# Attention block: second launches of maxima behind the fourth score, and other places for a launch, a variance's read and sum, and a transpose

## The chip, the cores and the metric

The kernel runs on one core of one Trainium2 chip. The metric is device time in microseconds (us) of the whole program, median over runs. The core has five engines with a queue each: PE (TensorE, matmuls), DVE (VectorE), ACT (ScalarE), POOL (GpSimd) and SP (SyncE, which here issues all DMAs). They run side by side and wait for each other by semaphores.

## The reference

One transformer block over 16 images of 256 channels and 32x32 pixels, that is 1024 tokens of 256 values, 8 heads of 32:

```python
res = layernorm(x_tok, norm_w, norm_b)
q, k, v = ...                                   # per head, with biases
qk = einsum('bshd,bthd->bhst', q, k) / sqrt(C)
attn = softmax(qk, axis=-1)
o = einsum('bhst,bthd->bshd', attn, v)
o = einsum('bshd,hdc->bsc', o, O_W) + O_b + x_tok
m = layernorm(o, ln2_w, ln2_b)
out = gelu(m @ W1.T + b1) @ W2.T + b2 + o
```

All of it is in f32 at the interface. The softmax needs each query's maximum before its exponentials are taken, so the scores are computed twice: once roughly for the maxima, once exactly for the exponentials.

## The kernel before, in words

The work of an image is a step of 32 slots (`step(b, par)`, written once for each engine). Image n's attention runs in step n; the tail of image n-1 (output projection O, second layernorm, MLP: W1, W2), the V projection and the first maxima of image n+1, and the first layernorm and QK projections of image n+2 are spread over the same 32 slots. Steps 1 to 13 hold all of this; step 0 has no MLP, step 14 no layernorm for a later image, step 15 nothing of a next image, and a short last step holds the tail of image 15 alone. In the trace step 7 begins at 1061.5 us and step 8 at 1198.1 us.

A slot holds four exact scores (`scores_for_exp`, one 128x512 tile for each of four heads, into the two banks of `scores_t`, tile `scores_t` in the trace). ACT takes the exponential of each into the ring `expo` (4 places); the score after next needs the bank, so it waits for the exponential. Two slots later PE multiplies these by V (`times_v`, tile `pv`), and POOL adds the tiles for the softmax's sum (`add_tile`, `exp_sum`); a place of the ring is free again when both are done.

The maxima: 43 launches for an image (`scores_for_max`, tile `scores_q`). A launch is three rough scores into the three banks of `scores_q`; DVE reduces all three at once (`take_max`, L642, tile `maxima`). There is one set of these banks, so a launch waits until the reduction of the launch before has ended. 11 of the 32 slots have two launches (`TWO_LAUNCHES`). PE's order in a slot is: scores 0 and 1, launch 1, `pv`, score 2, the first half of the slot's task, launch 2 if there is one, score 3, the second half of the task, further tasks. In the slot that follows one with two launches, `pv` stands ahead of launch 1 (`after_two`).

The tasks of each slot stand in the table `SCHEDULE`: V0..V3, O0..O3, W1_*, W2_*, QK0..QK7 are projections, SUMu the softmax's sums, MEAN and VAR the layernorms' sums over channels, NM the transpose of a finished set of maxima (`q_max`, joined on DVE by `join_max` in the slots of `JOINS`). All tasks write the two banks of `aux_ps` in turn; a task waits until the one before the last has been read. NM's result is scaled by DVE (`make_shift`, tile `shift`) and stored by SP as a row of `q_stack` (`load_shift`), which the first score of the next half image needs. `READ_AFTER` says behind which of the four exponentials ACT reads a task's result (behind the last where nothing stands), `PAIR_SUMS` in which slot POOL adds two halves ahead of a MEAN or VAR, `NORMALISE` where DVE multiplies by the inverse deviation. Every engine works in the order in which its own `step` is written; nothing is reordered at run time.

The lines that the trace names: every matmul is issued by the helper at L787 (L819 is the transpose), L560 is the exponential, L642 the reduction of maxima, L361 POOL's tile sum, L347 POOL's sum of halves, L624 the normalisation, L671 the sum into `y`, L385 the DMA of the shift.

Of the kernel before, what the change touches and what calls it, by code (L numbers as in the profile page):

```python
# [46 lines left out]
}  # L47

TWO_LAUNCHES = (0, 2, 5, 7, 13, 15, 18, 21, 24, 27, 29)
FIRST_TWO_LAUNCHES = (0, 2, 4, 5, 6, 7, 8, 10, 13, 15, 18, 21, 24, 27, 29)  # L50

AFTER_EXP = {11: ["z_hi0"], 13: ["z_hi1"], 5: ["square1_0"], 6: ["square1_1"], 12: ["square2_0"], 14: ["square2_1"]}
READ_AFTER = {"VAR1_0": 2, "QK5": 2, "QK6": 3}
PAIR_SUMS = {0: [("mean", 1, 0), ("mean", 1, 1)],
             8: [("square", 1, 0), ("square", 1, 1), ("mean", 2, 0), ("mean", 2, 1)],
             12: [("square", 2, 0)], 13: [("square", 2, 1)]}
NORMALISE = {11: (1, 0), 12: (1, 1), 17: (2, 0), 19: (2, 1)}
NORMALISE_FIRST = {11}
Z_LO = {11: 0, 12: 1}
GELU = {23}  # L60
DVE_HI = {3, 4}
JOINS = {13: 1, 29: 0}

LAYERNORM_PART = {1: "ln1", 2: "mlp"}
LN1 = ["MEAN1_0", "MEAN1_1", "VAR1_0", "VAR1_1"] + [f"QK{i}" for i in range(8)]
# [19 lines left out]
def build(nc, x, q_w, q_b, k_w, k_b, v_w, v_b, o_w, o_b, norm_w, norm_b, ln2_w, ln2_b, w1, b1, w2, b2, out):  # L85
# [9 lines left out]
    A_UNITS = HEADS * KT * HALVES  # L95
    LAUNCHES = -(-A_UNITS // BANKS_Q)
    LAUNCHES_0 = -(-A_UNITS // (GROUPS * BANKS_Q))
    AHEAD = LAUNCHES_0 + 3 + len([t for t in TWO_LAUNCHES if t >= 29])
    STACK = 3 * D
    SCALE = float(C) ** -0.5 / W_SCALE ** 2  # L100
    STACK_DMAS = 6 * COL_TILES
# [2 lines left out]
    def unit_of(s):  # L104
        return s // KT
# [6 lines left out]
    def has(b, part):  # L112
        if not isinstance(b, int):
            return True
        return {"mlp": b >= 1, "tail": b >= 1, "attend": b < B, "next": b + 1 < B, "ln1": b + 2 < B}[part]
# [12 lines left out]
    def is_first(b):  # L128
        return isinstance(b, int) and b == 0
# [12 lines left out]
    def tasks(b):  # L142
        return [t for s in range(SLOTS) for t in slot_tasks(b, s)]

    def slot_launches(b, s):

        two = FIRST_TWO_LAUNCHES if is_first(b) else TWO_LAUNCHES
        first = (LAUNCHES_0 if is_first(b) else LAUNCHES * b + AHEAD) + s + len([t for t in two if t < s])
        mine = [divmod(first + i, LAUNCHES) for i in range(2 if s in two else 1)]
        return [(n, i) for n, i in mine if n < B]  # L150

    FULL = len(tasks(1))
    assert SLOTS + len(TWO_LAUNCHES) == LAUNCHES
    assert [slot_launches(b, s)[0] for b in (0, 1) for s in (13, 29)] == [(1, 0), (1, LAUNCHES_0), (2, 0), (2, LAUNCHES_0)]
    assert slot_launches(1, 0) == [(1, AHEAD), (1, AHEAD + 1)]

    def aux_before(b):
# [15 lines left out]
    with ExitStack() as ctx:  # L173
# [129 lines left out]
        def unit_of_max(u):  # L303

            g, rest = divmod(u, A_UNITS // GROUPS)
            rest, j = divmod(rest, COL_TILES)
            t, kh = divmod(rest, HALVES)
            return g, j, t, kh
# [167 lines left out]
        def _(act):  # L476
# [110 lines left out]
            def step(b, par):  # L587
                for s in range(SLOTS):
                    names = slot_tasks(b, s)
                    for j in range(COL_TILES):  # L590
# [7 lines left out]
                        for task in names:  # L598
                            if READ_AFTER.get(task, COL_TILES - 1) == j:
                                read_aux(task, b, par)  # L600
# [10 lines left out]
        def _(dve):  # L611
# [89 lines left out]
            def step(b, par):  # L701
                for s in range(SLOTS):
                    names = slot_tasks(b, s)
                    launches = slot_launches(b, s)
                    group = JOINS.get(s)
                    if group == 0 and has(b, "next"):
# [78 lines left out]
        def _(pe):  # L785
# [72 lines left out]
            def scores_for_max(n, par, i):  # L858

                g = unit_of_max(units(i)[-1])[0]  # L860
                pe.wait_ge(hi_ready, 8 * n + 4 * (g + 1))
                at_least(pe, max_ready, LAUNCHES * n + i)
                for bank, u in enumerate(units(i)):
                    g, j, t, kh = unit_of_max(u)
                    last = mm(scores_q[:, bank, :], parts[par][0][0][cols[j], g, t * P:(t + 1) * P],
                              parts[par][1][0][cols[j], g, half[kh]], True, True)
                last.then_inc(scores_q_ready, 1)

            def scores_for_exp(b, s, j):

                u, t = unit_of(s), s % KT
                g, h = u // HALVES, u % HALVES
                if s == j == 0 and is_first(b):
                    pe.wait_ge(shift_unit_ready, 1)
                if s % (SLOTS // GROUPS) == 0 and j == 0:
                    pe.wait_ge(stack_loaded[g], 16 * STACK_DMAS * (b + 1))
                    pe.wait_ge(shift_loaded[g], 16 * (b + 1))
                i = COL_TILES * s + j
                at_least(pe, exp_ready, COL_TILES * SLOTS * b + i - BANKS_T + 1)
                mm(scores_t[:, i % BANKS_T, :], k_stack[0:STACK + 1, g * COL_TILES + j, t * P:(t + 1) * P],  # L880
                   q_stack[0:STACK + 1, g * COL_TILES + j, half[h]], True, True).then_inc(scores_t_ready, 1)
# [58 lines left out]
            def step(b, par):  # L940
                for s in range(SLOTS):
                    names = slot_tasks(b, s)
                    sums = 1 if names and names[0].startswith("SUM") else 0
                    launches = slot_launches(b, s)
                    split = (aux_parts(task, b, image_of(task, b)) for task in names[:1 - sums])
                    split = next(split, iter(()))
                    after_two = (s - 1) % SLOTS in (FIRST_TWO_LAUNCHES if is_first(b) else TWO_LAUNCHES)
                    after_gelu = s - 1 in GELU
                    for j in (0, 1):
                        if has(b, "attend"):  # L950
                            scores_for_exp(b, s, j)
                    if after_two:
                        late_times_v(b, par, s)
                    for n, i in launches[:1]:
                        scores_for_max(n, n % 2, i)
                    if not after_two:
                        late_times_v(b, par, s)
                    if after_gelu:
                        for _ in split:
                            pass  # L960
                        for task in names[1:]:
                            aux_task(task, b, image_of(task, b))
                    if has(b, "attend"):
                        scores_for_exp(b, s, 2)
                    if s in GELU:
                        for _ in split:
                            pass
                    next(split, None)
                    for n, i in launches[1:]:
                        scores_for_max(n, n % 2, i)  # L970
                    if has(b, "attend"):
                        scores_for_exp(b, s, 3)
                    for _ in split:
                        pass
                    if not after_gelu:
                        for task in names[1 - sums:]:
                            aux_task(task, b, image_of(task, b))
# [29 lines left out]
```

## Time and profile before

| what | value |
|---|---|
| median of three runs | 2328.24 us (2327.11 to 2328.32) |
| the profiled execution | 2328.34 us, span 2326.4 us |
| PE busy | 2179.3 us (94%), 12240 matmuls |
| POOL busy | 1844.1 us (79%) |
| DVE busy | 1733.4 us (75%) |
| ACT busy | 1534.5 us (66%) |
| maxima's reductions (L642) | 1200.1 us busy, 688 of them, mean 1744 ns |
| PE idle ahead of scores, mostly for exponentials | 63.3 us |
| PE idle ahead of launches, mostly for reductions | 50.0 us |

Busy time is the time in which an instruction of the engine ran; span is from the first to the last instruction. Matmuls are pipelined, so a matmul of 0.39 us is followed by the next after some 0.22 us; what a step of PE costs is therefore read from start to start. In the timeline a row `x3` is three instructions merged, and the bracket at its end is the idle time of the engine ahead of it and what ended it. A pause that is shorter than the modelled tail of the matmul before it does not show in a bracket, only in the starts. Steps 2 to 13 repeat each other to some nanoseconds, so step 7 stands for them.

### The profile page before, as it was taken

How to read it: one execution, taken by the hardware profiler on the slowest of the kernel's cores; microseconds unless marked ns; L12 is line 12 of the kernel's file. 1: busy time of each engine (PE TensorE's matmuls, PEld its weight loads, DVE VectorE, ACT ScalarE, POOL GpSimd, SP SyncE). 2: the span in 40 equal slices, each digit the busy share in tenths (PEclk: the TensorE clock that was granted, in tenths of full speed). 3: DMA queues.
4: the chain of work that ended last, by engine and by line, in shares of the span. 5: the costliest groups of instructions: out<-in, count | busy, mean ns of one | idle time of the engine just before them, and what ended most of it. 6: DMA issues, size and time to landing. Idle time of an engine off the chain costs nothing. (4 is left out here: it accounts for less than half of the span.)

```text
span 2326.4 us, 32504 instructions
## 1 busy us (share of the span) xinstructions
PE 2179.3 (94%) x12240; PEld 733.6 (32%) x12240; DVE 1733.4 (75%) x1520; ACT 1534.5 (66%) x2613; POOL 1844.1 (79%) x557
## 2 busy tenths in 40 slices
PE   6788999999999999999999999999999999998987
PEld 3322333333333333323333333333333333232222
DVE  7767777777778777777777777777777777776644
ACT  3356676767667676766767677676767767666662
POOL 2277988979798898979879897987989798787810
PEclk8779999999999999999999999999999999999999
DMA  4101112111121211112111111211111121101101
GB/s 104 32 6 41 46 46 64 31 52 46 28 64 46 61 29 41 50 41 64 46 54 30 42 49 46 64 46 49 34 37 55 46 64 27 47 19 37 55 1 54
DMA packets 65737, 104.64 MB, mean 45 GB/s; under 512 B 23856, under 2 KB 24624, under 8 KB 65584
## 3 DMA queue, kind: packets, MB, share of 16 engines
q1 hardware_dynamic: 65584, 102.57, 15.6%
q8 instruction: 100, 1.64, 0.3%
q14 instruction: 53, 0.43, 0.1%
HBM read 35.14 MB, written 16.78 MB: 22 GB/s over the span
## 5 line engine op out<-in xcount | busy, mean ns | idle before, releaser
L560 ACT ACTIVATE expo<-scores_t 128x512 f32<-128x512 f32 x2048 | 1152.6, 597 | 572.2 <-PE scores_t L787 561.0
L642 DVE TENSOR_REDUCE maxima<-scores_q 128x3 f32<-128x1536 f32 (+1 forms) x688 | 1200.1, 1744 | 370.9 <-PE scores_q L787 368.4
L361 POOL TENSOR_TENSOR exp_sum<-exp_sum,expo 128x2048 f32<-128x2048 f32 x294 | 1332.6, 4533 | 47.1 <-ACT expo L560 12.8
L787 PE MATMUL scores_t<-q_stack,k_stack 97*128 97x512 f16 x2048 | 715.3, 388 | 63.3 <-ACT expo L560 53.2
L787 PE MATMUL pv<-expo,v_tok 128*32 128x512 f32 x4096 | 550.5, 610 | 0.0
L361 POOL TENSOR_TENSOR exp_sum<-expo 128x2048 f32<-128x2048 f32 x62 | 281.4, 4539 | 282.6 <-PE aux_ps L787 247.8
L787 PEld LDWEIGHTS scores_t<-q_stack,k_stack 97*128 97x128 f16 x2048 | 185.1, 96 | 740.5 <-ACT expo L560 563.8
L787 PE MATMUL scores_q<-k_hi,q_hi 32*128 32x512 f16 x2048 | 272.9, 389 | 50.0 <-DVE maxima L642 42.0
L787 PEld LDWEIGHTS scores_q<-k_hi,q_hi 32*128 32x128 f16 x2048 | 71.5, 91 | 400.7 <-issue 342.4
L787 PE MATMUL aux_ps<-pair_sum,mean_ones 128*128 128x256 f32 x512 | 145.0, 390 | 17.3 <-POOL pair_sum L347 16.6
L787 PE MATMUL aux_ps<-hidden,w2t 128*128 128x512 f32 x256 | 132.7, 605 | 4.2 <-ACT hidden L565 4.2
L787 PE MATMUL aux_ps<-attended,wo 128*128 128x512 f32 x256 | 130.0, 593 | 2.2 <-DVE attended L666 2.2
L787 PE MATMUL aux_ps<-z,w1t 128*128 128x512 f32 x256 | 130.2, 593 | 0.8 <-DVE z L624 0.8
L787 PEld LDWEIGHTS pv<-expo,v_tok 128*32 128x32 f32 x4096 | 80.9, 108 | 127.7 <-issue 118.6
L787 PEld LDWEIGHTS aux_ps<-pair_sum,mean_ones 128*128 128x128 f32 x512 | 96.7, 195 | 42.6 <-issue 19.8
L347 POOL TENSOR_TENSOR pair_sum<-y 128x512 f32<-128x512 f32 x32 | 40.3, 1285 | 72.9 <-DVE y L671 70.6
L497 ACT ACTIVATE log_sum<-aux_ps 128x512 f32<-128x512 f32 x64 | 38.2, 597 | 89.5 <-PE aux_ps L787 89.5
L671 DVE SCALAR_TENSOR_TENSOR y<-aux_ps,bb,y 128x512 f32<-128x512 f32 x64 | 48.1, 751 | 62.4 <-PE aux_ps L787 62.4
L449 POOL TENSOR_TENSOR z_lo<-x,z_hi 128x512 f16<-128x512 f32 x64 | 74.2, 1181 | 9.1 <-ACT z_hi L512 9.1
L787 PE MATMUL aux_ps<-expo,sum_ones 128*32 128x512 f32 x640 | 81.0, 596 | 0.0
L787 PE MATMUL aux_ps<-wv_hi,z_hi 128*128 128x256 f16 x256 | 71.0, 277 | 0.0
L787 PE MATMUL aux_ps<-exp_sum,sum_ones 128*32 128x512 f32 x512 | 70.4, 623 | 0.4 <-issue 0.4
(93 smaller groups left out, 1855.7 us busy)
## 6 DMA issues: line engine op xcount, KB each, us to landing
x<-in_x_dram SPq DMA_DIRECT2D x16, 1024.0 KB, 4.9
q_stack<-q_hi SPq DMA_DIRECT2D x256, 64.0 KB, 2.0
k_stack<-k_hi SPq DMA_DIRECT2D x256, 64.0 KB, 2.0
y<-in_x_dram SPq DMA_DIRECT2D x16, 1024.0 KB, 4.8
out_dram<-y SPq DMA_DIRECT2D x32, 512.0 KB, 2.8
k_stack<-k_lo SPq DMA_DIRECT2D x128, 64.0 KB, 2.0
q_stack<-q_lo SPq DMA_DIRECT2D x128, 64.0 KB, 2.0
expo<-in_L_conv_W_dram SPq DMA_DIRECT2D x2, 256.0 KB, 3.1
```

The source lines that it names most:

```text
L347: add(pair_sum[which][:, h, :], src[:, 0, half[h]], src[:, 1, half[h]], ALU.add).then_inc(pair_sums(b, which, kind, h)[0], 1)
L361: add(exp_sum[:], first, expo[:, t % RING], ALU.add).then_inc(tiles_added, 1)
L449: last = nc.gpsimd.tensor_tensor(z1[1][:, k, half[h]], x1[:, k, half[h]], z1[0][:, k, half[h]], ALU.subtract)
L497: nc.scalar.activation(log_sum[:], aux_ps[:, sums[0], :], ACT.Ln).then_inc(sum_logged, 1)
L560: nc.scalar.activation(expo[:, s % RING, j, :], scores_t[:, (COL_TILES * s + j) % BANKS_T, :], ACT.Exp, scale=SCALE).then_inc(exp_ready, 1)
L642: nc.vector.tensor_reduce(maxima[:, of[0]:of[-1] + 1], scores_q[:, 0:len(of), :], AX.X, ALU.max).then_inc(max_ready, 1)
L671: nc.vector.scalar_tensor_tensor(y[:, k, half[h]], aux_ps[:, made[0], :], bias[:, k:k + 1], y[:, k, half[h]], ALU.add, ALU.add).then_inc(a ...
L787: return nc.tensor.matmul(dst, lhs, rhs, start=start, stop=stop, skip_group_check=True)
```

## The change

Six edits, all of order or place; no instruction's kind, shape or number changes, but that image 0's step holds one launch of maxima less and image 15's one more.

1. In the 11 slots of `TWO_LAUNCHES`, the second launch stands behind score 3 instead of ahead of it (`SECOND_AT_END`). In step 0 slots 4, 6 and 10 keep the old order.
2. Slot 15 has one launch instead of two, slot 8 two instead of one (in step 0 slot 8 had two already). Slot 9 thereby becomes a slot after two, slot 16 no longer is one.
3. The transpose NM0 goes from slot 29 (where it was the only task) to slot 30, behind W2_2; its join on DVE goes from the start of slot 29 to that of slot 30. All launches of maxima are one number lower from slot 16 on, which `AHEAD` accounts for.
4. ACT reads VAR1_0 (slot 10) behind the fourth exponential, not behind the third.
5. POOL's sum of the second half of squares ahead of VAR2_1 stands in slot 16, not in slot 13.
6. The assertions on the places of the joins follow.

```diff
-    29: ["NM0"], 30: ["W2_2"], 31: ["W2_3"],
+    30: ["W2_2", "NM0"], 31: ["W2_3"],
...
-TWO_LAUNCHES = (0, 2, 5, 7, 13, 15, 18, 21, 24, 27, 29)
-FIRST_TWO_LAUNCHES = (0, 2, 4, 5, 6, 7, 8, 10, 13, 15, 18, 21, 24, 27, 29)
+TWO_LAUNCHES = (0, 2, 5, 7, 8, 13, 18, 21, 24, 27, 29)
+FIRST_TWO_LAUNCHES = (0, 2, 4, 5, 6, 7, 8, 10, 13, 18, 21, 24, 27, 29)
+SECOND_AT_END = set(TWO_LAUNCHES)
...
-READ_AFTER = {"VAR1_0": 2, "QK5": 2, "QK6": 3}
+READ_AFTER = {"QK5": 2, "QK6": 3}
...
-             12: [("square", 2, 0)], 13: [("square", 2, 1)]}
+             12: [("square", 2, 0)], 16: [("square", 2, 1)]}
...
-JOINS = {13: 1, 29: 0}
+JOINS = {13: 1, 30: 0}
...
-    AHEAD = LAUNCHES_0 + 3 + len([t for t in TWO_LAUNCHES if t >= 29])
+    AHEAD = LAUNCHES_0 + 2 + len([t for t in TWO_LAUNCHES if t >= 30]) + 1
...
-                    for n, i in launches[1:]:
-                        scores_for_max(n, n % 2, i)
+                    if s not in SECOND_AT_END:
+                        for n, i in launches[1:]:
+                            scores_for_max(n, n % 2, i)
                     if has(b, "attend"):
                         scores_for_exp(b, s, 3)
+                    if s in SECOND_AT_END:
+                        for n, i in launches[1:]:
+                            scores_for_max(n, n % 2, i)
```

PE, slots 29 and 30 of a full step before (`ident,q_max` is the transpose NM0, `hidden,w2t` the halves of W2_2):

```order
L787 MATMUL scores_t<-q_stack,k_stack 128x512 x2
L787 MATMUL scores_q<-k_hi,q_hi 128x512 x3
L787 MATMUL pv<-expo,v_tok 32x512 x4
L787 MATMUL scores_t<-q_stack,k_stack 128x512
L819 MATMUL aux_ps<-ident,q_max 32x128
L787 MATMUL scores_q<-k_hi,q_hi 128x512 x3
L787 MATMUL scores_t<-q_stack,k_stack 128x512 x3
L787 MATMUL pv<-expo,v_tok 32x512 x4
L787 MATMUL scores_q<-k_hi,q_hi 128x512 x3
```

And in the changed kernel, to the end of slot 30:

```order
L789 MATMUL scores_q<-k_hi,q_hi 128x512 x3
L789 MATMUL pv<-expo,v_tok 32x512 x4
L789 MATMUL scores_t<-q_stack,k_stack 128x512 x2
L789 MATMUL scores_q<-k_hi,q_hi 128x512 x3
L789 MATMUL scores_t<-q_stack,k_stack 128x512 x2
L789 MATMUL pv<-expo,v_tok 32x512 x4
L789 MATMUL scores_q<-k_hi,q_hi 128x512 x3
L789 MATMUL scores_t<-q_stack,k_stack 128x512
L789 MATMUL aux_ps<-hidden,w2t 128x512
L789 MATMUL scores_t<-q_stack,k_stack 128x512
L789 MATMUL aux_ps<-hidden,w2t 128x512
L821 MATMUL aux_ps<-ident,q_max 32x128
```

The transpose has left the place between score 2 and launch 2 and closes slot 30; scores 2 and 3 of slot 29 now stand together ahead of launch 2, and between that launch and the next are two scores and `pv`, where three scores and `pv` were.

PE, slot 8 before (`attended,wo` is a half of O3), with the `pv` that opens it because slot 7 has two launches:

```order
L787 MATMUL pv<-expo,v_tok 32x512 x4
L787 MATMUL scores_q<-k_hi,q_hi 128x512 x3
L787 MATMUL scores_t<-q_stack,k_stack 128x512
L787 MATMUL aux_ps<-attended,wo 128x512
L787 MATMUL scores_t<-q_stack,k_stack 128x512
L787 MATMUL aux_ps<-attended,wo 128x512
```

And now:

```order
L789 MATMUL pv<-expo,v_tok 32x512 x4
L789 MATMUL scores_q<-k_hi,q_hi 128x512 x3
L789 MATMUL scores_t<-q_stack,k_stack 128x512
L789 MATMUL aux_ps<-attended,wo 128x512
L789 MATMUL scores_t<-q_stack,k_stack 128x512
L789 MATMUL scores_q<-k_hi,q_hi 128x512 x3
L789 MATMUL aux_ps<-attended,wo 128x512
```

A second launch has come between score 3 and the second half of O3; `pv` is not between the two launches here.

## Rows read from the trace of the kernel before

**Rows 1.** Stretches: window, length, busy per engine (instructions), PEclk granted, DMA, GB/s.

```profile
1061.40:1198.10 136.70, 132.97 (x763) 44.88 (x762) 105.47 (x93) 95.41 (x164) 118.83 (x36) 1.00 0.16 47
2018.10:2152.00 133.90, 123.61 (x699) 37.82 (x698) 93.92 (x75) 86.60 (x149) 108.99 (x28) 0.96 0.14 40
```

**Rows 2.** Waits of PE in step 7: who for whom, us, times, longest.

```profile
PE scores_t L787 <- ACT expo L560: 1.9, 4, 0.7
PE scores_q L787 <- DVE maxima L642: 1.4, 3, 0.6
```

**Rows 3.** Timeline, slots 29 and 30 of step 7: start, length, engine, instructions [idle].

```profile
1186.48 0.39 PE L787 MATMUL scores_q<-k_hi,q_hi 32*128 32x512 f16 x3
...
1187.01 1.75 DVE L642 TENSOR_REDUCE maxima<-scores_q 128x3 f32<-128x1536 f32 x1
...
1188.90 0.39 PE L787 MATMUL scores_q<-k_hi,q_hi 32*128 32x512 f16 x3 [0.60 <-DVE maxima L642]
...
1189.34 1.76 DVE L642 TENSOR_REDUCE maxima<-scores_q 128x3 f32<-128x1536 f32 x1 [0.58 <-PE scores_q L787]
...
1190.31 0.39 PE L787 MATMUL scores_t<-q_stack,k_stack 97*128 97x512 f16 x1 [0.47 <-ACT expo L560]
...
1191.62 0.39 PE L787 MATMUL scores_q<-k_hi,q_hi 32*128 32x512 f16 x3
...
1194.12 0.59 PE L787 MATMUL scores_t<-q_stack,k_stack 97*128 97x512 f16 x2
```

**Rows 4.** Timeline of PE around launch 2 of slot 15, step 7.

```profile
1126.43 0.38 PE L787 MATMUL aux_ps<-z_lo,wq_hi 128*128 128x512 f16 x1
1127.40 0.39 PE L787 MATMUL scores_q<-k_hi,q_hi 32*128 32x512 f16 x3 [0.60 <-DVE maxima L642]
...
1127.96 0.38 PE L787 MATMUL aux_ps<-z_hi,wq_hi 128*128 128x512 f16 x1
```

**Rows 5.** Timeline of PE in slot 8, step 7: launch, score 3, O3's second half.

```profile
1095.99 0.39 PE L787 MATMUL scores_q<-k_hi,q_hi 32*128 32x512 f16 x3
...
1097.40 0.38 PE L787 MATMUL scores_t<-q_stack,k_stack 97*128 97x512 f16 x1
1097.62 1.02 PE L787 MATMUL aux_ps<-attended,wo 128*128 128x512 f32 x2
```

**Rows 6.** Timeline of PE in slot 0, step 7: V0 ahead of and behind launch 2.

```profile
1064.09 0.27 PE L787 MATMUL aux_ps<-wv_hi,z_lo 128*128 128x256 f16 x1
...
1064.89 0.28 PE L787 MATMUL aux_ps<-wv_hi,z_hi 128*128 128x256 f16 x1
```

**Rows 7.** Timeline of PE in slot 18, step 7: launch 2 and VAR2_1's second half.

```profile
1140.32 0.39 PE L787 MATMUL scores_q<-k_hi,q_hi 32*128 32x512 f16 x3 [0.20 <-DVE maxima L642]
...
1140.87 0.60 PE L787 MATMUL aux_ps<-pair_sum,mean_ones 128*128 128x256 f32 x2
```

**Rows 8.** Timeline, slots 10 and 11 of step 7, PE and DVE.

```profile
1103.69 1.76 DVE L642 TENSOR_REDUCE maxima<-scores_q 128x3 f32<-128x1536 f32 x1 [1.90 <-PE scores_q L787]
...
1107.98 0.39 PE L787 MATMUL scores_t<-q_stack,k_stack 97*128 97x512 f16 x1 [0.53 <-ACT expo L560]
...
1108.47 1.28 DVE L624 TENSOR_TENSOR x<-x,aux_ps 128x512 f32<-128x512 f32 x2
...
1109.85 0.66 PE L787 MATMUL aux_ps<-pair_sum,mean_ones 128*128 128x256 f32 x2
```

**Rows 9.** Timeline of POOL at slots 15 and 16, and of ACT at slot 17's first exponential.

```profile
1127.19 1.27 POOL L347 TENSOR_TENSOR pair_sum<-hidden 128x512 f32<-128x512 f32 x1
1128.41 4.55 POOL L361 TENSOR_TENSOR exp_sum<-exp_sum,expo 128x2048 f32<-128x2048 f32 x1
...
1133.28 1.07 ACT L560 ACTIVATE expo<-scores_t 128x512 f32<-128x512 f32 x2
```

**Rows 10.** W2_2's read on DVE (timeline), and the shift's DMA (KB each, us to landing).

```profile
1194.32 0.75 DVE L671 SCALAR_TENSOR_TENSOR y<-aux_ps,bb,y 128x512 f32<-128x512 f32 x1 [0.49 <-PE aux_ps L787]
...
q_stack<-shift SPq DMA_DIRECT2D x32, 8.0 KB, 1.8
```

More of the change, by code:

```diff
@@ L153, in build @@
     assert SLOTS + len(TWO_LAUNCHES) == LAUNCHES
-    assert [slot_launches(b, s)[0] for b in (0, 1) for s in (13, 29)] == [(1, 0), (1, LAUNCHES_0), (2, 0), (2, LAUNCHES_0)]
+    assert slot_launches(0, 13)[0] == (1, 0) and slot_launches(1, 13)[0] == (2, 0)
+    assert slot_launches(0, 29)[-1] == (1, LAUNCHES_0) and slot_launches(1, 29)[-1] == (2, LAUNCHES_0)
     assert slot_launches(1, 0) == [(1, AHEAD), (1, AHEAD + 1)]
```

## The prediction, made before the changed kernel ran

> **What bounds the kernel now.** I read the stretches first: in step 7 PE is busy for 132.97 of 136.70 us, no other engine for more than 118.83 [rows 1]. So time is PE's, and what an order can give back is PE's pauses. The waits of PE name them: 1.9 us for exponentials and 1.4 us for reductions in a step of 136.70 [rows 2]. More than these 3.3 us (2.4%) plus pauses too short to show is not to be had in a step. Then the timeline, place by place, from start to start.
>
> The key number is the least distance of two launches. In slot 29 a reduction runs from 1187.01 for 1.75, and the launch that waits for it starts at 1188.90, 0.14 behind its end; its own reduction starts at 1189.34, 0.44 behind the launch, and takes 1.76 [rows 3]. With DVE free at once, launches cannot stand closer than 0.44 + 1.76 + 0.14 = 2.34 us. Wherever PE has less than 2.34 us of other work between two launches, it pauses.
>
> **The change, part by part, for a full step.**
>
> *Slots 29 and 30.* Before, launch 1 at 1186.48, launch 2 at 1188.90 (2.42: a join stood ahead of the reduction), score 1 of slot 30 held up 0.47 for an exponential, next launch at 1191.62, slot 31 at 1194.12 [rows 3]. Now the join comes later, so launch 2 stands at 1186.48 + 2.34 = 1188.82. Scores 2 and 3 precede it, so their exponentials are done early and the 0.47 goes. What is late next is DVE again: from launch 2 to the next launch PE has two scores (0.55, as from launch to score to next matmul in [rows 7]) and pv (1190.31 to 1191.62, 1.31), 1.86 together and less than 2.34. So a pause of 0.48 is left and the launch of slot 30 stands at 1191.16. From there to slot 31 it is 2.50 as before, plus the transpose, which I put at 0.11, half of the 0.22 from one 512-column matmul to the next [rows 5] (bounds 0 and 0.22). Slot 31 begins at 1193.77: 0.35 saved.
>
> *The launch taken from slot 15.* From the last matmul ahead of it to the first behind score 3 it is 1126.43 to 1127.96, 1.53, of which 0.60 is the wait [rows 4]. Without it two starts of 0.22 remain: 1.09 saved.
>
> *The launch given to slot 8.* Slot 8 follows a slot of two, so pv stands ahead of its launch 1 and not between its two launches. From launch 1 (1095.99) to score 3 it is 1.41, and O3's second half follows 0.22 later [rows 5]. The second launch, natural at about 1.72, must wait until 2.34, and the half of O3 follows 0.33 behind it (0.55 less 0.22): 2.67 instead of 1.63, 1.04 lost. So this edit by itself nets 0.05: the pause of slot 15 comes back in slot 8, nearly as long.
>
> *Slots 0, 2, 7 (V), 13, 27 (QK).* Launch 2 waits a little for the reduction there too, without showing. V0's pieces ahead of and behind it are 0.80 apart [rows 6]; now score 3 follows 0.11 behind the last piece (my half of 0.22 again), the launch some 0.3 behind that and the second half 0.33 later, 0.75. I take 0.05 for each of the five places, 0.25 (bounds 0 and 0.5). From such a second launch to the next slot's first PE has 1.86 and half a task of at least 0.6, over 2.34, so nothing new is late.
>
> *Slot 18.* Launch 2 stays tied to its reduction, but score 3 now lies inside the 0.20 pause and the time ahead of it: 0.55 from launch to VAR2_1's second half [rows 7] becomes 0.33, 0.22 saved. Score 1 of slot 19 also gets its bank earlier, but the read of VAR2_1 on ACT moves by the same 0.22, so I count no more.
>
> *VAR1_0 read one exponential later.* In slot 11 score 1 waits 0.53 for an exponential that stands behind this read [rows 8]. That wait goes. What is late next is the bank of MEAN2_1: it is the one that VAR1_0's inverse deviation occupies until DVE has normalised with it, which ends at 1108.47 + 1.28 = 1109.75; MEAN2_1 starts at 1109.85 even now [rows 8]. So PE arrives early and waits there: 0 (bounds 0 and 0.53 saved). ACT's last exponential of slot 10 comes earlier, which helps POOL.
>
> *POOL's square sum.* Now the sum of 1.27 stands ahead of slot 13's tile, which ends at 1132.96, 0.32 ahead of the exponential of slot 17 that overwrites its place in the ring [rows 9]. With PE over 1 us earlier by then this would bind; with the tile ahead of the sum it ends 1.2 earlier, and the margin stays near 0.3 or above. Value 0.
>
> *NM0 in slot 30.* Behind it are queued, on DVE, W2_2's sum and the shift, then slot 31's reduction; on SP the shift's DMA and the later store; and PE's first score of the next step waits for that DMA. W2_2's sum starts at 1194.32 now [rows 10], and 0.46 earlier then (the launch of slot 30 moves 0.46): it ends at 1194.61, the shift, a smaller tile, by 1195.36, and the DMA takes 1.8 [rows 10]: landed by 1197.2. Score 0 of step 8 comes at 1198.10 - 0.35 = 1197.75. Covered by at least 0.5; every us beyond that would cost one per step.
>
> The new pauses of slots 8 and 30 could also cost clock. The clock granted in step 7 was 1.00, with pauses of 0.60 among its waits [rows 1, 2]. The Trainium skill (TensorE: Matmul & The Clock Gate, "A second HAM failure mode: psum-queue depth-cycling") warns that frequent small idle times between groups of matmuls, from cycling through PSUM banks, can make the clock fall back and recover over and over. By that rule the time is that of the clock rival below; by the row it is nought, and I go by the row.
>
> Sum for a full step: -0.35 - 1.09 + 1.04 - 0.25 - 0.22 = -0.87 us; over steps 1 to 13, -11.3. The other steps are estimates from the same rows. Step 0: the launch of slot 15 goes (-1.09), slot 8 had two already; slots 5, 8, 18, 21 and 29 have no task left between the launches, so each is like 29 and 30, 0.4 to 0.46 (-2.1); the V and QK places -0.25: -3.4. Step 14: slots 13, 27 and 29 are such empty ones (-1.2), slot 18 -0.22, V -0.15, slot 8 +1.04, slot 15 -1.1: -1.6. Step 15: slots 0, 2, 7 empty (-1.2), slot 8 +1.04: -0.2. Together -16.5, with the small terms rounded towards where they rather fall (QK's places wait a little longer than V's) -17. The profiled execution took 2328.34, its span 2326.4; 2328.34 - 17 = 2311.3. The median before, 2328.24, lies 0.1 below that execution, so I say 2311.
>
> **The rivals.**
>
> *More is gained (VAR1_0 counts).* If the bank of MEAN2_1 is free in time after all, most of the 0.53 of slot 11 is kept: 13 x 0.53 = 7 more, 2304. For it speaks that the wait is on PE's row; against it that MEAN2_1 follows the normalisation by just 0.1.
>
> *POOL becomes the bound at slot 17.* If POOL's tile of slot 13 ends where it does now in spite of the move, the exponentials there wait for it: PE comes 1.09 + 0.05 earlier, the margin is 0.32, so 0.8 per step is given back: 13 x 0.8 = 10.4, 2322. Against it: the 1.27 that leaves its way.
>
> *It does not do what it says.* The pauses only change place: slot 8's takes slot 15's, and slots 29 and 30 keep theirs because the next launch always waits for DVE. If exponentials also eat what slot 18 and the V places give, 0.1 per step is left: 2325 to 2328.
>
> *Slower: DVE's queue of slots 8 to 10 overflows.* Slot 8's second reduction pushes O3's sum into y and the copy of pv (0.75 and a like one) towards slot 10, whose reduction heads the chain that ends in the normalisation of slot 11. DVE has been idle for 1.90 ahead of that reduction [rows 8]; the new launch takes 1 of it. Beyond 1.9 of delay each us costs one per step; if both operations slip behind the launch of slot 10, 1.5 is lost per step, 0.63 more than is gained: 13 x 0.63 = 8, 2336.
>
> *Slower: the clock.* If a full step had the 0.96 of step 14 [rows 1], 132.97 of work would take 138.5: 5.5 more per step, 2311 + 72 = 2383.
>
> **How the numbers follow.** The forecast, 2311, has 0.64; more gained 0.11; POOL 0.10; no effect 0.08; DVE's queue 0.05; the clock 0.02. The forecast's own bounds are 2306 to 2317 (V and QK places 0 or 0.5 per step, the transpose, step 0). I let the range reach most of the first two rivals: 2304 to 2321. What can be told from no change is 0.2%, 4.7 us: below 2323.6 is faster, which holds the forecast, the gain and POOL's case, 0.85; no effect is within it, and a part of the DVE case, 0.09; slower 0.06.
>
> **What would show it.** In the profile after: slots 29 and 30 with launches 2.34 apart three times running and no wait for an exponential in slot 30; slot 8 with a pause of 0.6 ahead of its second launch, slot 15 with none; score 1 of slot 11 unheld but MEAN2_1 waiting for the normalisation at L626; no wait of PE for q_stack's shift after the first; a step of 135.8. It would be wrong if ACT waits for POOL at slot 17, if the launch of slot 8 finds DVE late, or if the step's length falls by more than 1.3 or less than 0.4.

## The result, and the profile after

| what | before | after |
|---|---|---|
| median of four runs, side by side | 2327.68 us (2326.67 to 2328.32) | 2313.11 us (2311.15 to 2314.81) |
| ratio to before, 95% interval | | 0.9935 (0.9923 to 0.9947) |
| span of the profiled execution | 2326.4 us | 2312.8 us |
| full step, from its first score to the next step's | 136.66 us | 136.11 us |

The changed kernel is faster by 14.6 us; the forecast was 2311, with 2304 to 2321 around it. The time is where it was forecast, but it is not made up as forecast: a full step fell by 0.55 us, and the forecast had 0.87. One execution of experiment 5, 3050.23 us long at a mean clock of 0.654, ran in a slower state and is in no ratio here.

Stretches of the profile after: window, length, busy per engine (instructions), PEclk granted, DMA share, GB/s. The first is step 0, the second step 7, the third step 14.

```profile
102.40:234.80 132.40, 115.53 (x676) 34.05 (x676) 96.05 (x74) 84.56 (x152) 103.55 (x28) 0.94 0.08 22
...
1052.80:1188.90 136.10, 132.77 (x763) 44.84 (x762) 105.21 (x93) 95.39 (x163) 118.68 (x36) 1.00 0.17 47
...
2005.60:2137.30 131.70, 122.52 (x699) 37.74 (x698) 93.86 (x75) 86.20 (x149) 108.76 (x27) 0.97 0.15 41
```

The second row answers to the first of [rows 1]. PE is still busy for all but 3.3 us of the step. These are the waits of PE in step 7: who for whom, total us, times, longest.

```profile
PE scores_q L789 <- DVE maxima L644: 1.4, 3, 0.6
PE scores_t L789 <- ACT expo L562: 1.0, 3, 0.6
PE aux_ps L789 <- DVE x L626: 0.5, 1, 0.5
```

Beside [rows 2] the waits for exponentials have halved, those for reductions are as many and as long as before, and a wait for the normalisation is new. The sum of named waits went from 3.3 to 2.9, so 0.15 of the 0.55 comes from pauses too short to be named, net of what the change adds to PE's own work.

Place by place, from the start of a slot's first score to that of the next slot's, step 7 differs from before by (us):

| place | change | place | change |
|---|---|---|---|
| slots 29, 30 | -0.35 | slot 8 | +1.14 |
| slot 15 | -1.09 | slot 5 | +0.09 |
| slots 0, 2, 7, 13, 27 | -0.26 | slot 21 | +0.09 |
| slots 18, 19 | -0.18 | all others together | 0.00 |

The timeline of PE and DVE in slots 29 and 30 of step 7 (start, length, engine, line, operation, tiles, count, idle time ahead and what ended it):

```profile
1177.63 0.39 PE L789 MATMUL scores_q<-k_hi,q_hi 32*128 32x512 f16 x3
...
1179.97 0.40 PE L789 MATMUL scores_q<-k_hi,q_hi 32*128 32x512 f16 x3 [0.42 <-DVE maxima L644]
1180.30 0.61 PE L789 MATMUL scores_t<-q_stack,k_stack 97*128 97x512 f16 x2
1180.40 1.76 DVE L644 TENSOR_REDUCE maxima<-scores_q 128x3 f32<-128x1536 f32 x1 [0.58 <-PE scores_q L789]
...
1182.31 0.39 PE L789 MATMUL scores_q<-k_hi,q_hi 32*128 32x512 f16 x3 [0.41 <-DVE maxima L644]
...
1184.81 0.27 PE L821 MATMUL aux_ps<-ident,q_max 128*32 128x128 f32 x1
1184.91 0.60 PE L789 MATMUL scores_t<-q_stack,k_stack 97*128 97x512 f16 x2
...
1185.97 0.52 SPq L387 DMA_DIRECT2D q_stack<-shift  x1
```

The three launches stand 2.34 apart twice running, two pauses of 0.42 and 0.41 replace the 0.60 and the exponential's 0.47 of [rows 3], and the transpose costs PE 0.10. The shift's DMA is issued at 1185.97 and takes 1.8 as in [rows 10]; step 8's first score is at 1188.93, 1.16 behind its landing.

And the timeline of PE in slot 8, where the launch that left slot 15 now stands:

```profile
1087.29 0.39 PE L789 MATMUL scores_q<-k_hi,q_hi 32*128 32x512 f16 x3
1087.61 0.39 PE L789 MATMUL scores_t<-q_stack,k_stack 97*128 97x512 f16 x1
...
1087.84 1.02 PE L789 MATMUL aux_ps<-attended,wo 128*128 128x512 f32 x2
...
1088.70 0.38 PE L789 MATMUL scores_t<-q_stack,k_stack 97*128 97x512 f16 x1
...
1089.63 0.39 PE L789 MATMUL scores_q<-k_hi,q_hi 32*128 32x512 f16 x3 [0.55 <-DVE maxima L644]
1089.96 1.13 PE L789 MATMUL aux_ps<-attended,wo 128*128 128x512 f32 x2
...
1090.92 0.38 PE L789 MATMUL scores_t<-q_stack,k_stack 97*128 97x512 f16 x1
```

The launch waits 0.55, 2.34 behind the one before, as in the forecast. The surprise is the last two rows: the first half of O3 (1087.84), behind a score, hands over to the next score after 0.86 (1088.70); the second half (1089.96), directly behind a launch, after 0.96 (1090.92). That 0.10 is in no term of the forecast. In before the second half stood behind score 3 [rows 5] and never behind a launch.

The theory taken to the experiments: launches stand at least 2.34 apart; a launch directly ahead of a task half with f32 weights costs PE 0.1 more; the edits to VAR1_0's read and POOL's sum save nothing by themselves and serve as cover. The rivals: the gain is in the edits of step 0 or the square, or the 0.09 of slots 5 and 21 are waits for another engine.

### The profile page after: what moved, and what is told of

Same layout as the page of the kernel before. It is cut to its first block, busy times and chain, and to the rows that moved or that the text cites. A ratio compares the mean times of both kernels' runs of the same rounds, so it can differ in the third digit from the quotient of the medians.

```text
span 2312.8 us, 32504 instructions
## 1 busy us (share of the span) xinstructions
PE 2175.2 (94%) x12240; PEld 733.9 (32%) x12240; DVE 1729.8 (75%) x1520; ACT 1532.9 (66%) x2613; POOL 1844.1 (80%) x557
## 4 chain that ended last, share of the span: by engine, by line
PE 74%; ACT 10%; DVE 9%; issue 4%; POOL 2%; ACTq 0%; DMA 0%; POOLq 0%; DVEq 0%
PE aux_ps L789 32%; PE scores_t L789 17%; PE pv L789 16%; PE scores_q L789 8%; DVE maxima L644 6%; ACT expo L562 4%; POOL exp_sum L363 1%; ACT pair_sum L489 1%; ACT hidden L567 1%; DVE x L626 1%; ACT L567 1%; ACT L605 1%; DVE z L617 1%; DVE y L673 1%; ACT hidden L482 1%
## 5 line engine op out<-in xcount | busy, mean ns | idle before, releaser
L789 PE MATMUL scores_t<-q_stack,k_stack 97*128 97x512 f16 x2048 | 703.3, 386 | 45.5 <-ACT expo L562 35.0
L789 PE MATMUL aux_ps<-pair_sum,mean_ones 128*128 128x256 f32 x512 | 150.6, 403 | 22.2 <-POOL pair_sum L349 15.0
L789 PE MATMUL aux_ps<-attended,wo 128*128 128x512 f32 x256 | 135.2, 614 | 2.2 <-DVE attended L668 2.2
L679 DVE TENSOR_SCALAR hidden<-aux_ps,bb 128x512 f32<-128x512 f32 x64 | 47.9, 748 | 30.4 <-PE aux_ps L789 30.4
```

Source lines behind the costliest of these rows:

```text
L679: nc.vector.tensor_scalar(hidden[:, k, half[h]], aux_ps[:, made[0], :], bb1[:, k:k + 1], None, ALU.add).then_inc(aux_used[made[0]], 1)
L789: return nc.tensor.matmul(dst, lhs, rhs, start=start, stop=stop, skip_group_check=True)
```

## The experiments

Times are medians; each ratio is against runs of the kernel before on the same chip. Step lengths are those of the steady steps in each trace. Unless said otherwise, an edit is made in the changed kernel.

**1. The order of the second launch alone.** Into the kernel before, with its own 11 slots; the transpose, VAR1_0's read and the sum stay where they were.

```diff
+SECOND_AT_END = set(TWO_LAUNCHES)
...
-                    for n, i in launches[1:]:
-                        scores_for_max(n, n % 2, i)
+                    if s not in SECOND_AT_END:
+                        for n, i in launches[1:]:
+                            scores_for_max(n, n % 2, i)
...
+                    if s in SECOND_AT_END:
+                        for n, i in launches[1:]:
+                            scores_for_max(n, n % 2, i)
```

> The kernel before with one edit alone: the second launch behind score 3 in its own eleven slots (15 among them, not 8; NM0, VAR1_0 and the square sum where they were). Theory (the second launch's place is all of the gain, the exchange of slot 15 for slot 8 nets nothing or costs): a full step of 135.8 to 135.9 us, so 0.8 less than before's 136.66, and 2311 to 2315 us, as fast as the whole change. Rival (the places of launch, variance and sum carry a good part): a step of 136.3, 2320 us.

2313.33 us, ratio 0.9933 (0.9919 to 0.9948), step 135.88. So this one edit brings a larger step gain (0.77) than the whole change (0.55): -0.38 in slots 29 and 30, -0.22 in slot 15, -0.26 in the V and QK slots, -0.18 in slots 18 and 19, and +0.18 in slots 5 and 21; slot 17 gave back 0.08.

**2. All but that order.**

```diff
-SECOND_AT_END = set(TWO_LAUNCHES)
+SECOND_AT_END = set()
```

> The changed kernel with every second launch ahead of score 3 again, all else as changed. Theory (the other edits alone are worth nothing): slot 8 then pauses 0.94 between its launches, which costs 0.2 more than slot 15 gives back, a step of 136.7 to 136.9 us and 2326 to 2331 us. Rival (they carry a good part): a step of 136.3, 2320 us.

2329.18 us, ratio 1.0008 (0.9999 to 1.0018), step 136.85, 0.18 longer than before. Slot 8 is 1.27 longer than before, slot 15 is 1.10 shorter. Moving the launch and the other edits gain nothing by themselves.

**3. POOL's sum of squares back in slot 13.**

```diff
-             12: [("square", 2, 0)], 16: [("square", 2, 1)]}
+             12: [("square", 2, 0)], 13: [("square", 2, 1)]}
```

> The changed kernel with POOL's sum of the second half of squares in slot 13 again, ahead of slot 13's tile. Theory (that edit is cover for the others: it keeps POOL off the path): the tile ends 1.2 us later than in the changed kernel, its margin of 0.57 ahead of slot 17's exponential is used up, ACT waits for POOL in slot 17 and a step is 0.5 to 0.7 longer, 136.6 to 136.8 us; 2320 to 2323 us. Rival (POOL still in time, the edit is idle): 136.1 and 2313 us.

2321.07 us, ratio 0.9965 (0.9951 to 0.9980), step 136.71: slot 17 is 0.60 longer and no other slot differs. ACT and POOL around slot 17's first exponential in this kernel:

```profile
1121.39 1.27 POOL L349 TENSOR_TENSOR pair_sum<-hidden 128x512 f32<-128x512 f32 x1
1122.61 4.54 POOL L363 TENSOR_TENSOR exp_sum<-exp_sum,expo 128x2048 f32<-128x2048 f32 x1
...
1127.27 1.68 ACT L562 ACTIVATE expo<-scores_t 128x512 f32<-128x512 f32 x3 [0.52 <-POOL exp_sum L363]
```

The exponential waits 0.52 for POOL's tile, which ends 0.12 before it at 1127.15, and PE waits for the exponential. In the changed kernel two tiles run in one piece and the sum follows them:

```profile
1114.80 9.21 POOL L363 TENSOR_TENSOR exp_sum<-exp_sum,expo 128x2048 f32<-128x2048 f32 x2
1123.96 1.28 POOL L349 TENSOR_TENSOR pair_sum<-hidden 128x512 f32<-128x512 f32 x1
...
1124.57 2.15 ACT L562 ACTIVATE expo<-scores_t 128x512 f32<-128x512 f32 x4
```

The tiles end at 1124.01, 0.56 ahead of the exponential. The edit that was valued at nothing holds 0.60 per step. It is the rival of POOL at slot 17, kept off by the edit.

**4. The second launch of slots 5 and 21 ahead of score 3 again.**

```diff
-SECOND_AT_END = set(TWO_LAUNCHES)
+SECOND_AT_END = set(TWO_LAUNCHES) - {5, 21}
```

> The changed kernel with the second launch of slots 5 and 21 ahead of score 3 again, where an f32 half task (O1, W1_2) would follow it directly. Theory (a launch directly ahead of an f32 half makes that half 0.1 longer, and this is the part of the forecast that is missing): slots 5 and 21 are 4.44 us long as before instead of 4.53, a step of 135.92 instead of 136.10, 2310.5 us. Rival (the 0.09 has another cause, say the launch's distance to DVE): the slots stay at 4.53, 2313 us.

Step 135.92; slots 5 and 21 are each 0.09 shorter, and no other slot moved. These are the slots' ends in this kernel's trace, with the half of O behind score 3:

```profile
1079.87 0.39 PE L789 MATMUL scores_q<-k_hi,q_hi 32*128 32x512 f16 x3
1080.19 0.39 PE L789 MATMUL scores_t<-q_stack,k_stack 97*128 97x512 f16 x1
1080.42 1.02 PE L789 MATMUL aux_ps<-attended,wo 128*128 128x512 f32 x2
1081.28 0.38 PE L789 MATMUL scores_t<-q_stack,k_stack 97*128 97x512 f16 x1
```

The half takes 0.86 here. In the changed kernel the same place of step 7 reads:

```profile
1076.43 0.39 PE L789 MATMUL scores_q<-k_hi,q_hi 32*128 32x512 f16 x3
1076.75 1.12 PE L789 MATMUL aux_ps<-attended,wo 128*128 128x512 f32 x2
1077.71 0.60 PE L789 MATMUL scores_t<-q_stack,k_stack 97*128 97x512 f16 x2
```

There it is 0.96, with no wait named ahead of the launch, of the half or of the score. A short pause need not show in a bracket, but the 0.10 lies inside the half: in the trace its second matmul follows the first after 0.53 here and after 0.43 in kernel 4, and the score follows the second after 0.43 in both. So the 0.1 is a cost of the order and not a wait for another engine. The whole time, 2313.82 (ratio 0.9934, 0.9919 to 0.9949), does not show the 2.3 us that 13 steps of 0.18 should give: step 0 of this kernel took 138.3 in its profile, against 132.4 in the changed one (on step 0 see below).

**5. VAR1_0's read behind the third exponential again.**

```diff
-READ_AFTER = {"QK5": 2, "QK6": 3}
+READ_AFTER = {"VAR1_0": 2, "QK5": 2, "QK6": 3}
```

> The changed kernel with ACT reading VAR1_0 behind the third exponential of slot 10 again. Theory (that edit moves a wait and saves none): score 1 of slot 11 waits 0.5 for its exponential again and MEAN2_1 no longer for the normalisation, slot 11 stays 4.79 us, a step 136.10 and 2313 us; POOL's margin at slot 17 shrinks from 0.57 to some 0.2. Rival (the later read saves the wait of slot 11): a step of 136.6, 2320 us.

No slot of step 7 differs from the changed kernel and the step is 136.10; only POOL's margin at slot 17 falls, from 0.56 to 0.21. Three executions took 2310.57 to 2316.90 us; their ratio, 0.9949 (0.9929 to 0.9969), covers that of the changed kernel. So this edit is cover too, smaller and not needed here.

**6 to 8. Another place for the launch that left slot 15.** In 6 it stands in slot 10, in 7 in slot 23, in 8 in slot 15 as before, behind score 3 now. (In 7 and 8 step 0's list, `FIRST_TWO_LAUNCHES`, gets the same slot, and `AHEAD` counts the launches as it did before the change.)

```diff
-TWO_LAUNCHES = (0, 2, 5, 7, 8, 13, 18, 21, 24, 27, 29)
+TWO_LAUNCHES = (0, 2, 5, 7, 10, 13, 18, 21, 24, 27, 29)   # 6
+TWO_LAUNCHES = (0, 2, 5, 7, 13, 18, 21, 23, 24, 27, 29)   # 7
+TWO_LAUNCHES = (0, 2, 5, 7, 13, 15, 18, 21, 24, 27, 29)   # 8
```

> The changed kernel with the launch that left slot 15 put into slot 10 instead of slot 8 (slots 9 to 11 are otherwise single). Theory (a launch costs its 0.4 and what is short of 2.34 between two launches; in slot 10 pv stands between them, and slot 11 waits for DVE anyway): slot 8 back to 4.02 us (-1.14), slots 10 and 11 together 0.4 to 0.6 longer, a step of 135.5, 2304 to 2307 us. Rival (DVE's reduction pushes MEAN2_0, the normalisation and z_hi back by its whole 1.76): a step of 136.7 or more, 2321 us.

> The changed kernel with that launch in slot 23 (behind score 3, between QK3 and QK4, where ACT is busy with the Gelu). Theory: slot 8 -1.14; the launch takes 0.4 of PE in slot 23 and delays QK5's bank on DVE, 0.5 in slots 23 to 25 together; a step of 135.5, 2304 to 2307 us. Rival (the reads of QK3 and QK4 queue behind the reduction and hold PE up by its whole 1.76): a step of 136.7, 2321 us.

> The changed kernel with that launch back in slot 15, behind score 3 as all others. Theory (the exchange of 15 for 8 costs rather than saves once the second launch stands behind score 3): slot 8 -1.14, slot 15 +0.87, a step of 135.84 instead of 136.10 us, 2309 to 2311 us. Rival (slot 8 is the better place): a step of 136.1 or more, 2313 us.

| launch in | time, us | ratio, 95% interval | step, us | price of the launch |
|---|---|---|---|---|
| slot 8 (the change) | 2313.11 | 0.9935 (0.9923 to 0.9947) | 136.11 | 1.14 |
| slot 15, at its end | 2312.45 | 0.9929 (0.9914 to 0.9943) | 135.83 | 0.87 |
| slot 23 | 2308.35 | 0.9908 (0.9891 to 0.9924) | 135.52 | 0.55 |
| slot 10 | 2302.86 | 0.9884 (0.9868 to 0.9900) | 135.40 | 0.43 |

The price is the sum of the slots that grow over what they are without it. Slot 8 was the dearest of the four. The steps came within 0.1 of what was expected; the times missed their ranges, 2302.86 by 1.1 below, 2308.35 and 2312.45 by 1.4 and 1.5 above. The times hold the start and the end of the program too: beside the changed kernel's profile, that of kernel 6 has steps 1 to 13 8.8 shorter, step 0 2.8 longer and the stretch from step 15 on 4.8 shorter. So the price of a place is read from the step. The timeline of slot 10 in kernel 6 shows why slot 10 is cheap:

```profile
1092.25 0.39 PE L789 MATMUL scores_q<-k_hi,q_hi 32*128 32x512 f16 x3
...
1092.58 1.07 PE L789 MATMUL pv<-expo,v_tok 128*32 128x512 f32 x8
...
1094.23 0.38 PE L789 MATMUL scores_t<-q_stack,k_stack 97*128 97x512 f16 x1
1094.60 0.39 PE L789 MATMUL scores_q<-k_hi,q_hi 32*128 32x512 f16 x3
1094.92 1.56 PE L789 MATMUL aux_ps<-pair_sum,mean_ones 128*128 128x256 f32 x6
```

Slot 9 has one launch, so slot 10 keeps `pv` between its two: they stand 2.35 apart, nearly all of it PE's own work (the launch follows score 3 after 0.37; in slot 0 of the changed kernel, after 0.31), and no wait for DVE is named. The launch also falls where PE had a pause that no bracket of PE shows: from the second half of VAR1_0 to the next score it is 1.40 here and 1.61 in the changed kernel, where MEAN2_0 waits for its bank. In slot 8, which follows a slot of two, `pv` is spent ahead of launch 1. 0.18 of slot 10's price is in slot 11, where MEAN2_1 waits 0.67 instead of 0.50 for the normalisation.

**9. The launch in slot 10, and slots 5 and 21 as in experiment 4.**

```diff
-TWO_LAUNCHES = (0, 2, 5, 7, 8, 13, 18, 21, 24, 27, 29)
+TWO_LAUNCHES = (0, 2, 5, 7, 10, 13, 18, 21, 24, 27, 29)
-SECOND_AT_END = set(TWO_LAUNCHES)
+SECOND_AT_END = set(TWO_LAUNCHES) - {5, 21}
```

> The launch that left slot 15 stands in slot 10, and the second launch of slots 5 and 21 stands ahead of score 3 again, so that no launch of these two slots is directly ahead of an f32 half. Theory (a launch directly ahead of an f32 half costs about 0.1 us, and the two gains add): the steady step is 135.40 - 0.18 = 135.2 us, slots 5 and 21 each 0.09 us shorter than with the launch in slot 10 alone, and the time about 2300 us. Rival (the 0.1 us of slots 5 and 21 is cover for something that then waits): the step stays at 135.4 and the time at 2303.

2300.33 us, ratio 0.9882 (0.9862 to 0.9902), step 135.22; slots 5 and 21 are 0.09 shorter each than in kernel 6. The two gains add in the step; in the time the 2.5 us lie within the two kernels' scatter.

**10. Slot 29's second launch in slot 30, ahead of its score 3,** on top of 9 (and `AHEAD` and step 0's list follow).

```diff
-TWO_LAUNCHES = (0, 2, 5, 7, 10, 13, 18, 21, 24, 27, 29)
+TWO_LAUNCHES = (0, 2, 5, 7, 10, 13, 18, 21, 24, 27, 30)
-SECOND_AT_END = set(TWO_LAUNCHES) - {5, 21}
+SECOND_AT_END = set(TWO_LAUNCHES) - {5, 21, 30}
```

> As the kernel with launch in slot 10 and slots 5 and 21 undone, and the second launch of slot 29 moved to slot 30, ahead of its score 3, so that slot 29 keeps one launch and slot 30 has two. Theory (each pair of launches in one slot pays its pause from the distance of the two launches alone): slots 29 and 30 together fall from 7.8 to about 7.7 us, the step to about 135.1 and the time to about 2298. Rival (the two exponentials behind the moved launch come later than the score that needs their place): slot 30 or the one behind it has a wait of score for ACT of over 0.5 us, the step is 135.3 or more, and the time 2302 or more.

2299.63 us, ratio 0.9879 (0.9863 to 0.9894), step 135.16. Slot 29 fell by 0.27, slot 30 grew by 0.21. PE and ACT from slot 29's third score on in this kernel:

```profile
1174.01 0.60 PE L789 MATMUL scores_t<-q_stack,k_stack 97*128 97x512 f16 x2
...
1174.44 2.17 ACT L562 ACTIVATE expo<-scores_t 128x512 f32<-128x512 f32 x4 [0.77 <-PE scores_t L789]
...
1175.09 0.88 PE L789 MATMUL scores_t<-q_stack,k_stack 97*128 97x512 f16 x2 [0.47 <-ACT expo L562]
```

The pauses for DVE are gone from both slots. But with no launch behind them, slot 29's last two scores are followed at once by slot 30's first two, and four scores in a row go at the pace of ACT, whose four exponentials take 2.17 us; the first score of slot 30 waits 0.47. The two slots together are 7.76 us, where the theory had 7.7 and the kernel without the edit 7.82: half of the expected gain went into the new wait, and neither expectation held whole. Kernels 9 and 10 are the fastest of all here, level with each other by their intervals, and about 28 us faster than before; by the intervals kernel 6 is not told from them.

## Why the prediction was right, and where it was not

- *Least distance of launches, 2.34.* Held to the hundredth in slots 8, 29 and 30; experiment 6 shows it from the other side.
- *Slots 29 and 30, -0.35; slot 15, -1.09.* Measured -0.35 and -1.09. The transpose, put at 0.11, took 0.10.
- *Slots 0, 2, 7, 13, 27, -0.25.* Measured -0.26.
- *Slot 8, +1.04.* The wait, 0.6, came as 0.55 in the rows, and the half of O3 starts 0.33 behind the launch as written. The step that failed is what follows: the half was taken to last as long as in [rows 5]. It lasts 0.10 more behind a launch. Measured +1.14.
- *Slots 5 and 21.* They have no term in the sum. Their launches had no wait before, so the working passed over them; with the same 0.10, less 0.01 each, they cost 0.18. This is the largest part of what the forecast missed.
- *Slot 18, -0.22.* Slot 18 is 0.13 shorter, and slot 19, which the forecast put at nothing, 0.05: -0.18 together. VAR2_1's half has f32 weights too and now stands directly behind a launch, which takes back 0.10: 0.54 from its start to the next score (1131.93 to 1132.47), where its first half takes 0.43 (1130.82 to 1131.25):

```profile
1130.82 0.60 PE L789 MATMUL aux_ps<-pair_sum,mean_ones 128*128 128x256 f32 x2
1131.25 0.38 PE L789 MATMUL scores_t<-q_stack,k_stack 97*128 97x512 f16 x1
1131.61 0.39 PE L789 MATMUL scores_q<-k_hi,q_hi 32*128 32x512 f16 x3
1131.93 0.70 PE L789 MATMUL aux_ps<-pair_sum,mean_ones 128*128 128x256 f32 x2
1132.47 0.60 PE L789 MATMUL scores_t<-q_stack,k_stack 97*128 97x512 f16 x2
```

- *Full step.* 0.10 (slot 8) + 0.18 (slots 5, 21) + 0.04 (slot 18) - 0.01 (V and QK) = 0.31 of the 0.32 between -0.87 and -0.55. The forecast took it for steps 1 to 13, 11.3 us; measured are 6.4 for steps 2 to 13 and nothing in step 1, so 4.9 us of the forecast's gain are not there. In step 1 the places changed as in the others, but slot 1 grew by 0.51, with a pause for which the profile names no releaser (1.0 us, 0.4 before).
- *VAR1_0, 0.* Held: the wait of slot 11 went from the exponential to the normalisation, from 0.53 to 0.50, and the slot kept its length; experiment 5 shows the same for the edit alone. The rival built on it fell.
- *POOL's square, 0.* Held for the change as made, and the price if the cover were gone, put at 0.8 per step, is 0.60 in experiment 3.
- *NM0.* Held, with a margin of 1.16 where at least 0.5 was written.
- *Step 0, -3.4.* It starts 3.1 later in the profile after and is 9.1 shorter, 6.0 together, which by accident makes up for part of the full steps. The cause is not in the forecast's working: step 0 holds a stretch in which TensorE was granted the lower of its two clocks, 1.2 GHz (0.50), and that stretch is shorter now. Stretches of before, the whole of step 0 and then pieces of 10 us (columns as above):

```profile
99.30:240.80 141.50, 122.02 (x678) 34.31 (x679) 98.20 (x75) 85.36 (x152) 104.00 (x28) 0.89 0.09 27
...
110.00:120.00 10.00, 8.34 (x57) 3.90 (x55) 8.27 (x8) 5.65 (x10) 9.71 (x3) 1.00 0.01 2
120.00:130.00 10.00, 8.06 (x28) 1.29 (x32) 5.27 (x3) 5.04 (x9) 7.80 (x3) 0.50 0.00 0
130.00:140.00 10.00, 8.32 (x36) 1.78 (x28) 5.01 (x3) 3.69 (x6) 7.70 (x3) 0.50 0.00 0
140.00:150.00 10.00, 7.76 (x44) 2.03 (x43) 5.81 (x5) 4.44 (x8) 2.44 (x2) 0.84 0.01 2
```

And the last three of these pieces in after, where the whole step has a clock of 0.94:

```profile
120.00:130.00 10.00, 6.44 (x41) 1.22 (x34) 7.73 (x6) 6.09 (x11) 9.57 (x4) 0.95 0.00 0
130.00:140.00 10.00, 8.32 (x34) 2.22 (x35) 5.35 (x4) 3.74 (x7) 9.61 (x3) 0.53 0.00 0
140.00:150.00 10.00, 8.17 (x60) 2.12 (x58) 7.55 (x5) 5.48 (x11) 1.74 (x3) 1.00 0.01 2
```

  Before, the clock stands at 0.50 from 120 to 140 us and at 0.84 in the piece behind; after, it is low in one piece alone. At 0.50 PE is busy for 8.06 and 8.32 of 10 us with 28 and 36 matmuls, at 1.00 for 8.17 with 60: the time is in longer matmuls more than in pauses. Ahead of its fall before, PE was busy for 8.34 of 10 us at 1.00. Across the profiles step 0 goes with that clock: 141.5 and 141.9 us at 0.89 and 0.88 in the two kernels with the old order (before and experiment 2); 132.4 to 133.2 at 0.94 and 0.95 in the three that have the same launches in step 0 (the change, experiments 3 and 5); 135.1 to 138.4 at 0.89 to 0.94 in the seven where one or more of its second launches stand elsewhere. The clock is not all of it, as 132.4 and 135.1 both stand at 0.94. What makes the clock rise earlier in the new order was not separated from what the shorter pauses save; it is one profile of each kernel.
- *Steps 14 and 15.* Step 14 is 2.2 shorter (-1.6 forecast), at a clock of 0.97 where [rows 1] have 0.96; 1.3 of it lies in slot 25, which has no term in the forecast. From the start of step 15 to the end it is 1.1 longer (-0.2 forecast). That is in the last stretch, from the start of step 15's last slot on: 53.0 us at a granted clock of 0.87, before 51.5 at 0.92, with 113 matmuls both times. Experiment 5, with the same launches, has 51.7 at 0.92 there, so this length does not go with the places of the launches. What sets the clock there stays open.
- *The clock.* In the steady steps it stayed at 1.00 of 2.4 GHz, with pauses of 0.55 in slot 8 and 0.42 in slots 29 and 30. The rule of the Trainium skill that the forecast weighed (TensorE: Matmul & The Clock Gate, "A second HAM failure mode: psum-queue depth-cycling") is not seen in those steps, and the row was the better guide.

Where the 0.10 comes from is shown by the weight loads of PE. These are the ones of slot 8 in the changed kernel: start, length, tiles, count.

```profile
1087.61 0.42 PEld L789 LDWEIGHTS aux_ps<-attended,wo 128*128 128x128 f32 x2
...
1089.60 0.13 PEld L789 LDWEIGHTS scores_q<-k_hi,q_hi 32*128 32x128 f16 x3 [1.23 <-issue]
1089.95 0.30 PEld L789 LDWEIGHTS aux_ps<-attended,wo 128*128 128x128 f32 x2 [0.23 <-issue]
```

Behind a score the f32 weights begin to load at 1087.61, 0.23 ahead of their first matmul (1087.84). Behind a launch they begin at 1089.95, with their first matmul (1089.96): the load found no cover. The first matmul is then 0.70 long, and the other three of O3 are 0.59. A launch is not needed for this. In slot 10 of the same step MEAN2_0 waits for its bank, behind matmuls of the same 128 rows:

```profile
1097.90 1.78 PE L789 MATMUL aux_ps<-pair_sum,mean_ones 128*128 128x256 f32 x6
1098.54 0.73 PEld L789 LDWEIGHTS aux_ps<-pair_sum,mean_ones 128*128 128x128 f32 x4 [0.45 <-DVE attended L668]
```

Its load begins with its first matmul at 1098.54; that matmul is 0.48 long, its neighbours 0.38, and the next follows after 0.32 instead of 0.22. In steps 2 to 13 of the changed kernel an f32 load begins with its matmul in 72 places, 48 behind a launch and 24 behind a wait for DVE (slots 10 and 11), and in all of them the next matmul comes 0.10 later than elsewhere. So the price is that of an f32 weight load without cover, and a launch is one thing that takes the cover away. The f16 halves of V and QK behind a launch have no cover either (V0's load and matmul both start at 1056.19), and their next matmul comes 0.01 later; an f16 load takes 0.10 there, an f32 load 0.19.

The Trainium skill says that a weight load overlaps a matmul in flight only when it goes to other row groups of the array (TensorE: Matmul & The Clock Gate, "Part 3: Packing small matmuls — row/col tiling"). The rows behind the launch agree with it. Those behind the score do not: the score has 97 rows and the load 128, so they share rows, and the load still starts with the score at 1087.61; here the measurement decides. The Trainium skill also says that changing the tiling mode drains the engine (TensorEngine Tiling (Array Packing), "Key Properties"). That fits the missing cover behind a launch, as the launch's matmuls are 32 rows high and the half's 128, but slot 10 pays the 0.10 without such a change. Why a load does not run ahead behind a launch was not separated further.

## What to carry to other kernels

Where a single buffer is reused, write down the least distance of two uses from the trace (here 0.44 + 1.76 + 0.14) and put them where the bounding engine has that much work of its own between them: the place alone changed the price of one launch from 1.14 to 0.43 us per step. Cost a move for every slot that it touches, also those with no wait before, and look up what the moved instruction's new neighbours do behind it: here, whether an f32 weight load still runs ahead of its matmul. A pause of that engine that its own brackets do not show is a good place for it, as in slot 10. An edit that saves nothing by itself may be the cover without which the others pay: test it by undoing it alone.

## What the runs showed that was not expected

- A half task with f32 weights (two matmuls of 128x512) directly behind a launch of 32-row matmuls hands over after 0.96 us, behind a score after 0.86; with 128x256 it is 0.54 against 0.43. The same 0.10 is paid without a launch wherever the half's weight load starts with its matmul, as behind the waits of slots 10 and 11; an f16 half pays 0.01.
- In these profiles an order of PE that differs in a few launches goes with a shorter or longer stretch at 1.2 GHz near the start of the program (120 to 150 us), and step 0 differs by up to 9 us with it, more than the 6.4 us that the change saves in steps 2 to 13 together. A change of 0.18 us per full step shows in the trace's step length and not in the time.
